# Attention with latent keys: the half-width score entry first in each head, the weighing ahead of the query product

## What was changed

TILES lists the score entries of a head in the order in which they are issued. The entry of tile 3 moves from the last place to the first, so a pair's entries are now tile 3, tile 7, tiles 6 and 0, 5 and 1, 4 and 2, query, twice. At a query entry (Q_SLOT, entries 5 and 11) the weighing of the entry five places back is now issued ahead of the query product and not behind it. That weighed entry is the first of the head: tile 7 before, tile 3 now.

```diff
--- before.py
+++ after.py
@@ -49,7 +49,7 @@
 
 
 
-TILES = ((7,), (6, 0), (5, 1), (4, 2), (3,))
+TILES = ((3,), (7,), (6, 0), (5, 1), (4, 2))
 ENTRIES = [x for a in range(2) for x in [("S", a, tiles) for tiles in TILES] + [("Q", a, ())]]
 NE = len(ENTRIES)
 NS = NE - 2
@@ -1304,10 +1304,13 @@
 
         def pair(b, p, first, last):
             for e in range(NE):
+                weigh_now = e in Q_SLOT
+                if weigh_now:
+                    weigh(b, p, first, e - LAG)
                 issue(b, p, e, first, last)
-                if e >= LAG:
+                if e >= LAG and not weigh_now:
                     weigh(b, p, first, e - LAG)
-                elif not first:
+                elif not first and not weigh_now:
                     weigh(b, p - 1, False, e - LAG + NE)
                 if e in SUMS_AT["pe"] and not first:
                     g = SUMS_AT["pe"].index(e)
```

## What the kernel has to compute

```python
x = x + _layernorm(attn(_layernorm(x)))
x = x + _layernorm(ffn(_layernorm(x)))

# attn
q = _rms_norm(x @ wq_a.T, q_norm_w) @ wq_b.T            # 32 heads x (128 + 64)
kv = x @ wkv_a.T                                        # 64 latent + 64 rotated
kv_up = _rms_norm(kv_c, kv_norm_w) @ wkv_b.T            # k_nope, v: 32 heads x (128 + 128)
scores = (q_nope . k_nope + rope(q_pe) . rope(k_pe)) / sqrt(192)
scores = jnp.where(causal, scores, finfo.min)
out = softmax(scores) @ v
return out.reshape(b, s, 32 * 128) @ wo.T

# ffn: base_out plus a low-rank delta of the top 2 of 16 experts
```

## The kernel as it stood

| what | before |
|---|---|
| measured time, median of 3 runs | 1520.8 us (1509.31 to 1521.45) |
| profiled execution, its time and span | 1516.89 us, 1515.0 us |
| granted TensorE clock, mean | 0.947 |
| busy share PE, DVE, ACT, POOL | 84%, 72%, 65%, 51% |
| busy between 950 and 1050 us: PE, DVE, ACT, POOL | 84.51, 80.84, 84.37, 67.94 us |
| busy between 170 and 250 us: PE, DVE, ACT, POOL | 65.97, 66.61, 68.22, 71.94 us |
| DVE maximum L948: busy, idle before it | 366.7 us, 122.0 us (121.4 of it until PE L1260) |
| ACT exponential L714: busy, idle before it | 365.4 us, 84.4 us |

### One profiled run, no edit

One profiled execution on the slowest core, in us unless ns is written; L12 is line 12 of the kernel. 1 busy time (PEld: TensorE's weight loads), 2 busy tenths in 40 slices (PEclk: granted clock), 3 DMA queues, 4 the chain that ended last, 5 costly groups with the idle time before them and its releaser, 6 DMA issues.

```text
span 1515.0 us, 35638 instructions
## 1 busy us (share of the span) xinstructions
PE 1271.1 (84%) x12848; PEld 773.5 (51%) x12848; DVE 1088.8 (72%) x1826; ACT 980.5 (65%) x1901; POOL 776.5 (51%) x408
## 2 busy tenths in 40 slices
PE   6797887878888887999985788888888878789996
PEld 4444555555555555445553455554555555544553
DVE  6547788787888787245577778887888788724555
ACT  6448788788888887111126878888888888711111
POOL 2108899896767665000012767766676676500000
PEclk9659999999999999999998999999999999999999
DMA  7559788888887778600100887877888687860000
GB/s 272 156 191 166 150 178 160 166 179 157 155 157 150 153 137 148 190 1 15 69 22 22 149 150 149 160 142 145 157 154 157 130 160 150 148 191 2 15 14 28
DMA packets 631411, 196.62 MB, mean 130 GB/s; under 512 B 612800, under 2 KB 618048, under 8 KB 630464
## 3 DMA queue, kind: packets, MB, share of 16 engines
q1 hardware_dynamic: 631360, 195.94, 61.9%
HBM read 37.36 MB, written 7.50 MB: 30 GB/s over the span
## 4 chain that ended last, share of the span: by engine, by line
issue 32%; PE 24%; DVE 18%; POOL 14%; ACT 11%; DMA 1%; DVEq 0%; POOLq 0%; ACTq 0%; SPq 0%
DVE nmax L948 8%; PE ps L1271 7%; ACT ps L714 5%; ACT work L721 4%; DVE work L1004 4%; POOL work L504 3%; POOL work L506 3%; PE ps L1256 3%; PE ps L1260 3%; PE ps L1259 3%; POOL work L510 3%; POOL work L508 3%; PE ps L1222 1%; PE ps L1218 1%; DVE big L988 1%
## 5 line engine op out<-in xcount | busy, mean ns | idle before, releaser
L948 DVE TENSOR_REDUCE nmax<-ps 128x1 f32<-128x1024 f32 (+7 forms) x512 | 366.7, 748 | 122.0 <-PE ps L1260 121.4
L714 ACT ACTIVATE ps<-ps,nmax 128x1024 f32<-128x1024 f32 (+7 forms) x512 | 365.4, 715 | 84.4 <-DVE nmax L948 83.7
L1004 DVE SCALAR_TENSOR_TENSOR work<-ps,work 128x1024 f16<-128x1024 f32 (+1 forms) x320 | 357.1, 1116 | 55.7 <-ACT work L721 46.8
L721 ACT ACTIVATE work<-ps 128x1024 f16<-128x1024 f32 (+1 forms) x320 | 300.1, 938 | 37.3 <-ACT ps L714 3.0
L1256 PE MATMUL ps<-akT,work 128*128 128x512 f16 (+3 forms) x768 | 254.0, 331 | 68.1 <-DVE work L1004 51.8
L503 POOL TENSOR_TENSOR work<-work,sin_d 64x1024 f32<-64x1024 f32 x62 | 146.1, 2356 | 305.3 <-DVE work L968 218.3
L1259 PE MATMUL ps<-akT,work 128*128 128x512 f16 (+3 forms) x768 | 252.4, 329 | 0.0
L1260 PE MATMUL ps<-akT,work 128*128 128x512 f16 (+3 forms) x768 | 252.4, 329 | 0.0
L1300 PE MATMUL ps<-lat,work 128*128 128x64 f16 x2304 | 238.3, 194 | 9.6 <-DMA work<-work 4.4
L1302 PE MATMUL ps<-lat,work 128*128 128x64 f16 x2304 | 238.5, 194 | 0.0
L1301 PE MATMUL ps<-lat,work 128*128 128x64 f16 x2304 | 238.5, 194 | 0.0
(11 more groups left out here) (157 smaller groups left out, 2126.6 us busy)
## 6 DMA issues: line engine op xcount, KB each, us to landing
work<-work SPq DMA_TRANSPOSE x640, 3.2
big<-in_x SPq DMA_DIRECT2D x4, 1024.0 KB, 6.5
big<-in_wot SPq DMA_DIRECT2D x8, 512.0 KB, 4.6
work<-in_wot SPq DMA_DIRECT2D x8, 512.0 KB, 4.8
work<-in_x SPq DMA_DIRECT2D x8, 512.0 KB, 5.0
work<-split_weights SPq DMA_DIRECT2D x2, 2048.0 KB, 13.8
out<-work SPq DMA_DIRECT2D x8, 512.0 KB, 2.8
work<-split_weights SPq DMA_DIRECT2D x2, 1184.0 KB, 8.1
```

What stands on the lines that cost most here:

```text
L714: ins = act.activation(scores_of(e)[:, lo:hi], scores_of(e)[:, lo:hi], ACT.Exp, bias=nmax[:, k:k + 1], accum_out=rsum[:, a, i:i + 1])
L721: act.activation(parts[j][:, 0:cols], scores_of(e)[:, 0:cols], ACT.Copy, scale=PSCALE).then_inc(hi_ready, 1)
L948: ins = dve.tensor_reduce(nmax[:, k:k + 1], scores_of(e)[:, lo:hi], AX_X, ALU.max, negate=True)
L1004: dve.scalar_tensor_tensor(out=parts[j][:, cols:2 * cols], in0=scores_of(e)[:, 0:cols], scalar=PSCALE, in1=parts[j][:, 0:cols], op0=ALU.mu ...
```

## Timing with the edit

New time over old: 0.9738, so faster.

The changed kernel takes 1471.16 us (median of 4, 1458.09 to 1473.07) against 1515.05 us for the kernel before in the same runs: a ratio of 0.9738, with a 95% interval of 0.9685 to 0.979.

What follows compares the result with a forecast made beforehand. No engine is full; a ring closing at each query product sets the pace. 62 turns x 1.25 = 78 us, less 13, is 65 us less, shaded to 61: 1460 us, range 1430 to 1496.

Steps and rivals of the forecast that it cites:

- The ring at the query: Attention loop: query product waits for VectorE's low part, next head's scores wait behind it, VectorE starves 1.87 us a turn.
- The turn before, 16.05 us: Attention loop before the change: one turn from query to query takes 16.05 us, read between 1010.41 and 1026.46 us.
- The turn after, 14.8 us: Attention loop after the change: one turn estimated at 14.8 us, 1.25 us less than before.
- The clock: Query product: if shorter idle time keeps its matmuls from running slowly, part of its 3.7 us goes too.
- ScalarE then bounds the turn: Attention loop: if part of the query's 3.7 us also goes, ScalarE limits the turn.
- The weighing: Behind the query product: weighing, an estimated 0.35 us for the small entry, leaves the path there.
- The wait for the sums: Each second query: weighing waits for the sums' low part (0.64 us), about 0.9 us more, mostly hidden by VectorE's backlog.
- The prediction's way to the slower side: Second queries: VectorE's holes stay unfilled, sums and weighing delay each by 1.3 us; 50 us more, 1570 us; slower 0.06.
- The ends: Each batch starts with a tile needing the whole rotated query and ends with a full entry: some 8 us for both.
- GpSimd in the early pairs: Early pairs: GpSimd, 90% busy, caps the gain there, about 5 us.

## Afterwards

### Why the prediction was right, and where its size was off

**Outcome.** The prediction was 1460 us in a range of 1430 to 1496, faster by over 1% with a chance of 0.87. The kernel took 1471.16 us, 2.6% less than before by the ratio. The gain was 44 us by the medians, where 61 us were forecast.

**The main cause.** Two things make up the gain, and both come from the order of the entries: TensorE's clock hardly ever falls at the query products any more, and the turn at full clock is shorter. A turn is the work of one head, from one query product to the next. With the new order of entries alone the kernel took 0.9737 of the time before, as with the whole change (0.9738). Of the 38.6 us that the 60 turns of the attention loops lost, 21.3 us is what the loops of the kernel before lose when part of TensorE's gap ahead of the query is filled with repeated matmuls and nothing else changes (idle time ahead of the query 30.1 instead of 114.6 us): that is the time of turns in which the granted clock fell. 13 of 60 turns took 16.28 to 17.06 us at a clock of 0.90; with the filler, and with the change, none did. (Where half of the exponential of tile 7 was left out of the changed kernel, three turns took 16.42 to 16.72 us at a clock of 0.90, so the new order makes such turns rarer and does not rule them out.) The other 17.3 us is the shorter turn at full clock, in the second batch 14.98 and 14.82 us instead of 15.44 and 15.07. There a full entry ahead of the query gives VectorE and ScalarE work while the query runs, and the half-width scores behind it are ready sooner: VectorE's idle time until scores are filled fell from 122.0 to 40.7 us, and the filler alone brought it only to 98.9 us. How much of the 17.3 us is the full entry ahead of the query and how much the half-width one behind it, no run separates. The split is read from one execution of each kernel; other executions of the kernel before took 1502 to 1522 us, so its clock's share may differ from one to the next.

**The ring at the query.** The prediction said that the query waits for VectorE's low part, the next head's scores wait behind the query, and VectorE starves meanwhile. That was right: with the change the idle time ahead of the query fell from 114.6 to 25.2 us, and the query left the chain of waits: it made up 7% of it over the whole kernel before, and is not among its fifteen largest parts after, of which the least has 1%. Part of the first figure moved rather than went: 50.3 us of idle time now stand ahead of the weighing in front of the query.

**The turn before, 16.05 us: this term was mis-sized.** The prediction took the length of a turn from one, between 1010 and 1026 us, and used it for all. Its granted clock was 0.91. Turns at full clock took about 15.1 and 15.44 us, 13 of 60 took 16.28 to 17.06 us, and the mean was 15.60 us. So the saving per turn was 0.64 us and not 1.25, and 60 turns gave 38.6 us, where 78 us were counted for 62. The sign of it was at hand: the query's ten matmuls took 3.69 us, 0.37 us each, while the score matmuls of the same width just behind them started 0.22 us apart.

**The turn after, 14.8 us.** It was 14.96 us in the mean: the estimate was good to 0.2 us. This is in part luck, since it was to be ScalarE that bounds the turn, and it doesn't (below).

**The clock.** The prediction had it as a side remark, that part of the query's time might go if a shorter gap kept its matmuls from running slowly, and named no price for it. But the turn it started from was one with the lower clock, so the sum counted the clock's loss in all 62 turns, where it stood in 13 of 60. The clock is over half of the gain in the loops, 21.3 of 38.6 us. The Trainium skill, "TensorE: Matmul & The Clock Gate", section "The HAM clock gate", says that the gate knows two states only, half rate and full rate; in a turn of the kernel with the weighing in front in the old order the query's matmuls start 0.43 us apart and at full clock 0.22 us apart, which agrees. Its section "HAM oscillation — how this bites in real kernels" describes a kernel in which the wait between two bursts of matmuls, being long enough, throws the engine back to half rate each time. Here the fall after a gap was seen in some turns only: TensorE idled 1.7 to 2.0 us ahead of every query of the loops but the first, and the long turns were 13 of 60. Filling the gap ended them, and the profiled execution was 23 us of 1515 shorter with more work to do.

**"ScalarE then bounds the turn": wrong.** With 0.35 us less ScalarE work in each turn (the exponential of tile 7 cut to half of its columns) the turns of the second batch stayed at 14.98 and 14.82 us. With GpSimd shorter by 2.2 us a turn (its busy time fell from 778.5 to 642.0 us over 62 rotations) they stayed too. With GpSimd out of the way the chain of waits closes in 14.97 us over the bank of the full entry behind the half-width one: scores of tile 7, VectorE's maxima, low parts and sums in their order, twice ScalarE's exponential of two tiles (1.46 us) and its f16 high part (1.03 us), the last low part, and the scores again. The exponential of tile 7 isn't on it. That this ring sets the turn in the changed kernel as well is read from that chain and from the unchanged turns. The changed kernel's own chain passes through GpSimd once in two turns, and no run shortened the ring itself, so it is argued and not shown.

**The weighing.** The prediction had it leave the path behind the query and shorten the turn. In the new order its place made no difference that can be measured: a ratio to the kernel before of 0.9737 with the weighing behind, 0.9738 in front, 0.9685 with it in front at the first head only, with intervals that overlap widely, and loops of 898.1, 897.4 and 898.3 us.

**The wait for the sums.** The prediction gave it 0.9 us at each second query, mostly hidden. TensorE idled 1.86 us there, of which nothing showed: taking it away left the turns at 14.97 and 14.82 us. In the old order the same wait is ruinous: with the weighing in front and the order left as it was, nearly every second turn grew, most of them to 19.2 us, and the kernel took 1594.6 us, 5.0% more than before. The prediction's way to the slower side (the wait delays every second query and VectorE's holes do not fill, 1570 us) was thus a real one without the new order. Its sizes were not those: the delay of the query was 2.3 us and not 1.3, and another 1.9 us came from the lower clock during the query, which it had not counted.

**The ends.** They were to cost 8 us for both batches. Outside the loops the profiled kernel was 5.2 us shorter and not longer: 1.7 us ahead of the first query copy, 2.2 us between the loops, 1.3 us behind them. The kernel with the filler, whose entries stand in the old order, differs from the kernel before by as much there (0.4 us less, 1.2 us more, 2.7 us less), so no cost of 8 us is seen, and the 5.2 us are not shown to be the change's.

**GpSimd in the early pairs.** About 5 us of gain were to be lost there. With GpSimd's rotation cut by 2.2 us in each turn, the first loop took 5.8 us less (444.67 against 450.49 us), 1.4 us of it in its first turn: about right.

### What to carry to other kernels

Before a length is read off one period of a loop, take the granted clock of that period and the mean over all of them; one sequence of start times does both. An idle TensorE ahead of a long burst of matmuls can cost twice, once for the gap and once for the burst at the lower clock, and repeated work in the gap is a cheap way to measure the second part alone. Moving work in front of the product that paces a ring is safe only if that work waits for nothing that comes later than what the product waits for; where it does, give the other engines a longer backlog first.

### What the runs showed of the hardware

The granted clock does not follow from the gap ahead of the query alone. The kernel before idled 1.7 to 2.0 us there in nearly every turn and had 13 long turns of 60, at a clock of 0.90; the changed kernel idles 0.7 us and 1.86 us ahead of its bursts in alternation and kept a clock of 1.00 from the third turn of each loop on; the new order alone idled 1.0 us ahead of each query (63.4 us in all) and had no turn over 15.76 us; the changed kernel with half of the exponential of tile 7 left out had three turns at 0.90 in its first loop; with the weighing in front in the old order the gap was 2.83 us in the turn looked at, and the clock fell in nearly every second turn. What tells these apart was not settled.

Ahead of the first loop seven of the eight profiled executions ran at a low clock (0.63 to 0.66 between 40 and 80 us), in a stretch in which weights are folded. In the kernel before TensorE was busy, by the profile, for all of the 25.00 us between 80 and 105 us, at a granted clock of 0.50; in the eighth execution, that of the kernel with the shorter exponential, it had 1.00 there. Between 40 and 120 us, from the changed kernel:

```profile
40.00:80.00 40.00, 33.73 (x128) 18.02 (x128) 22.13 (x46) 17.30 (x42) 2.09 (x4) 0.66 0.56 165
80.00:120.00 40.00, 33.92 (x139) 17.55 (x138) 20.84 (x35) 20.80 (x42) 9.94 (x5) 0.67 0.67 193
```

and from the eighth, which got the higher clock in that stretch:

```profile
40.00:80.00 40.00, 31.65 (x164) 17.75 (x164) 26.25 (x55) 21.78 (x53) 2.69 (x5) 0.86 0.64 216
80.00:120.00 40.00, 28.66 (x269) 16.33 (x268) 29.59 (x43) 29.59 (x58) 24.24 (x13) 1.00 0.90 212
```

The first query copy then came 16 us sooner (91.56 against 107.49 us). That is as much as most effects studied here, and it would explain most of the spread between single executions of one kernel: of the changed kernel the one of 1458.09 us had a mean granted clock of 0.978, those of 1469 to 1473 us one of 0.965 to 0.967. No trace of that execution shows it.
